# Attention sums by TensorE products, transposed expert values and norms on GpSimd in an eight-layer kernel

### Which function is being tuned?

```python
def _layernorm(x, axis=-1, eps=1e-05):
    m = jnp.mean(x, axis=axis, keepdims=True)
    v = jnp.var(x, axis=axis, keepdims=True)
    return (x - m) / jnp.sqrt(v + eps)

# layer 1, cross-attention: 16 heads of 8; layer 2 has the same with rotary
# positions, no bias and no mask, and a plain softmax
scores = jnp.einsum('bhqd,bhkd->bhqk', Q, K) * scale + bias
e = jnp.exp(scores - m)
attn = e / (1.0 + jnp.sum(e, axis=-1, keepdims=True))
out = jnp.einsum('bhqk,bhkd->bhqd', attn, V) ... @ W_o.T

# layer 1, experts: 8 attentions with their own weights; each token
# takes the two experts with the highest probability, weighted by gates
def expert_step(acc, params):
    q, k, v = ...                      # (B, 16 heads, S, 8)
    p = jax.nn.softmax(jnp.einsum('bhqd,bhkd->bhqk', q, k) * scale, axis=-1)
    o = jnp.einsum('bhqk,bhkd->bhqd', p, v)
    o = o.transpose(0, 2, 1, 3).reshape(B, S, E) @ ow.T + ob_
    return (acc + o * g[..., None], None)
```

### What does the change do?

Norms: POOL adds epsilon and raises to the power of -0.5; ACT's square root and DVE's reciprocal go. POOL's clearing of buffers comes after the norm of its layer. Cross-attentions: keys are spread over eight heads in 64 rows, by POOL alone; sums come from PE products with a matrix of ones, into the bank of the value product; DVE inverts 128x128 sums and multiplies the turned output once. In layer 1, DVE adds half of the bias. Experts: probabilities are scaled on POOL by gate over sum before they are turned; the value product has its operands swapped, so its output is turned already; DVE masks each slot, and sixteen output products per tile add the slots.

```diff
-                order.link(v.reciprocal(rstd[:, 4 * j:4 * j + 4], rstd[:, 4 * j:4 * j + 4]))
...
-        def norm_scalar(a, n):
...
-                a.activation(rstd[:, 4 * j:4 * j + 4], MV[:, 4 * j:4 * j + 4, 1], ACT.Sqrt, bias=W("eps"))\
+        def norm_pool(g, n):
...
+                g.tensor_scalar(shifted[:, half], MV[:, half, 1], EPS, None, ALU.add).then_inc(own_pool, 1)
+                g.wait_ge(own_pool, 2 * n + j + 2)
+                g.tensor_tensor(rstd[:, half], shifted[:, half], minus_half[:, 0:4], ALU.pow).then_inc(std_ready, 1)
+            g.wait_ge(std_ready, 2 * n + 2)
...
         def attend_tensor(pe, A):
...
-                            ins = pe.matmul(bank[S_BANK[half]][SEQ * b:SEQ * b + SEQ, :],
-                                            QT[:, q0 + SEQ * b:q0 + SEQ * b + SEQ],
...
+                            rows = slice(SEQ * half, SEQ * half + SEQ)
+                            ins = pe.matmul(bank[S_BANK[half]][SEQ * b:SEQ * b + SEQ, :],
+                                            QT[rows, q0 + SEQ * b:q0 + SEQ * b + SEQ],
+                                            A.keys[rows, i, b].rearrange("p h k -> p (h k)"),
...
+                    if A.biased:
+                        pe.matmul(bank[O_BANK][:, P:2 * P], W("ones", rows=1), W("ones", rows=1),
+                                  start=True, stop=False)
+                    for j in (0, 2, 4, 6, 1, 3, 5, 7):
+                        at = 1024 * (g % 2) + P * j
+                        ins = pe.matmul(bank[O_BANK][V_COLS * (j // 2):V_COLS * (j // 2 + 1), P:2 * P],
+                                        W("sum_cols", V_COLS * (j % 2), V_COLS), PTB[:, at:at + P],
+                                        start=(j % 2 == 0 and not A.biased), stop=(j % 2 == 1))
                     ins.then_inc(a_pv, 1)
...
         def attend_scalar(a, A):
...
-                    for h in range(POOL_HEADS, HEADS):
-                        ins = a.mul(A.keys[:, g % RING_K, :, h, :], keys, W("head_rows", h, 1))
...
-                    a.copy(OTB[:, P * (g % 2):P * (g % 2) + P], bank[O_BANK][:, 0:P]).then_inc(a_ots, 1)
...
         def attend_vector(v, o, A):
...
-                        v.tensor_reduce(sums[half], probs[:, 8 * half:8 * half + 8], AX.X, ALU.add)\
...
-                            o.link(v.tensor_scalar(sums[half], sums[half], 1.0, None, ALU.add))
-                        v.reciprocal(sums[half], sums[half]).then_inc(a_inv, 1)
...
-                    v.scalar_tensor_tensor(probs[:, 8:16], probs[:, 8:16], gated,
...
+                            o.link(v.tensor_tensor(scores, scores, bias1[:, i, 8:16, :], ALU.add))
...
+                    v.reciprocal(inverse, bank[O_BANK][:, P:2 * P]).then_inc(a_inv, 1)
+                    v.wait_ge(a_inv, g + 1)
...
+                    v.tensor_tensor(OTB[:, P * (g % 2):P * (g % 2) + P], bank[O_BANK][:, 0:P], inverse, ALU.mult)\
...
         def attend_pool(gp, A):
...
-                    shape = [P, 2, POOL_HEADS, SEQ]
...
-                    gp.tensor_tensor(probs, probs, r[:, :, None].to_broadcast([P, 8, SEQ]), ALU.mult)\
...
+                shape = [P, 2, PAIRS_H, SEQ]
+                gp.tensor_tensor(A.keys[:, i], keys[:, :, None, :].to_broadcast(shape),
...
         def l1f_vector(v, o):
...
+                    v.tensor_scalar(pair_w[u % 2], inv, pair_gates[:, at:at + 1], None, ALU.mult).then_inc(m_w, 1)
...
-                    v.tensor_tensor(here, bank[3 + u % 2][:, :].rearrange("p (h s k) -> p h s k", h=4, s=2)[:, :, 1],
-                                    here, ALU.add).then_inc(m_both, 1)
+                    for s_ in range(2):
+                        ins = v.tensor_tensor(slot_outs(u, s_),
+                                              bank[3 + u % 2][:, :].rearrange("p (h s k) -> p h s k", h=4, s=2)[:, :, s_],
+                                              pick_t[:, s_, SEQ * b:SEQ * b + SEQ][:, None, :]
+                                              .to_broadcast([P, 4, SEQ]), ALU.mult)
...
-                    v.tensor_tensor(pair_o[u % 2].rearrange("p (g d) -> p g d", d=HEAD_DIM),
...
         def l1f_tensor(pe):
...
-                        ins = pe.transpose(bank[3 + u % 2][:, P * j:P * j + P], pair_o[u % 2][:, P * j:P * j + P],
-                                           ident)
...
-                        ins = pe.matmul(bank[3 + u % 2][:, P * j:P * j + P], pair_pt[u % 2][:, P * j:P * j + P],
-                                        vbd[:, q % 2, b % 4, 4 * (u % 2) + j, :], start=True, stop=True)
+                        ins = pe.matmul(bank[3 + u % 2][:, P * j:P * j + P], vbd[:, q % 2, b % 4, 4 * (u % 2) + j, :],
+                                        pair_pt[u % 2][:, P * j:P * j + P], start=True, stop=True)
...
         def y_tensor(pe, t):
...
-                ins = pe.matmul(y, mt_all[:, j, :], W("e_o", P * j, P), start=False, stop=(j == PAIRS_H - 1))
+                for s_ in range(2):
+                    ins = pe.matmul(y, mt_all[s_][:, j, :], W("e_o", P * j, P), start=False,
+                                    stop=(j == PAIRS_H - 1 and s_ == 1))
...
+        def expert_pool(g):
...
+                    g.tensor_tensor(probs, probs, pair_w[u % 2][:, :, None].to_broadcast([P, 8, SEQ]), ALU.mult)\
+                        .then_inc(m_norm, 1)
```

More of the change, by code:

```diff
@@ L112, in build @@
         rstd = sb("rstd", TILES)
+        shifted = sb("var_eps", TILES)
+        minus_half = sb("minus_half", 4)
         rowmax = sb("rowmax", HEADS)
@@ L614, in build @@
         S_BANK, PT_BANK, O_BANK, PJ_BANK, Y_BANK = (0, 1), (2, 3), 4, (5, 6), 7
+        inverse = SCR[:, 8192:8192 + P]
         def attend_tensor(pe, A):
             for s in range(A.n + lead_out + 1):
[L619 to L629, removed]
                 i = s - lead_s
@@ new lines, in attend_tensor @@
+                    if g > 0:
+                        pe.wait_ge(a_sub, 2 * g)
+                    for b in range(2):
+                        for half in range(2):
+                            rows = slice(SEQ * half, SEQ * half + SEQ)
+                            ins = pe.matmul(bank[S_BANK[half]][SEQ * b:SEQ * b + SEQ, :],
+                                            QT[rows, q0 + SEQ * b:q0 + SEQ * b + SEQ],
+                                            A.keys[rows, i, b].rearrange("p h k -> p (h k)"),
+                                            start=not A.biased or half == 1, stop=True)
+                            if b == 1:
+                                ins.then_inc(a_s, 1)
@@ L640, in attend_tensor @@
+                i = s - lead_t
+                if 0 <= i < A.n:
+                    g = A.first + i
                     for half in range(2):
+                        pe.wait_ge(a_exp, 2 * g + half + 1)
                         if g > 0:
[L642 to L647, removed]
@@ L648, in attend_tensor @@
-                        for b in range(2):
-                            ins = pe.matmul(bank[S_BANK[half]][SEQ * b:SEQ * b + SEQ, :],
-                                            QT[:, q0 + SEQ * b:q0 + SEQ * b + SEQ],
-                                            A.keys[:, g % RING_K, b, 8 * half:8 * half + 8, :]
-                                            .rearrange("p h k -> p (h k)"), start=not A.biased, stop=True)
-                        ins.then_inc(a_s, 1)
+                            pe.wait_ge(a_pt[half], g)
@@ L654, in attend_tensor @@
+                        for j in range(4):
+                            at = 1024 * (g % 2) + HALF * half + P * j
+                            ins = pe.transpose(bank[PT_BANK[half]][:, P * j:P * j + P], PB[:, at:at + P], ident)
+                        ins.then_inc(a_t, 1)
                 i = s - lead_pv
@@ L696, in attend_scalar @@
         def attend_scalar(a, A):
-            for s in range(A.n + lead_pv + 1):
+            for s in range(A.n + lead_t + 1):
                 i = s - 1
@@ L796, in attend_vector @@
                         v.wait_ge(a_s, 2 * g + half + 1)
+                        if A.biased and half == 1:
+                            o.link(v.tensor_tensor(scores, scores, bias1[:, i, 8:16, :], ALU.add))
                         v.tensor_reduce(m, scores, AX.X, ALU.max).then_inc(a_max, 1)
-                    if g >= 2:
-                        v.wait_ge(a_t, 2 * (g - 1))
-                    for half, (probs, scores, m) in enumerate(parts):
+                        if g >= 2 and half == 0:
+                            v.wait_ge(a_t, 2 * (g - 1))
                         v.wait_ge(a_max, 2 * g + half + 1)
@@ new lines, in attend_vector, with attend_pool @@
+                    v.wait_ge(a_pv, g + 1)
+                    v.reciprocal(inverse, bank[O_BANK][:, P:2 * P]).then_inc(a_inv, 1)
+                    v.wait_ge(a_inv, g + 1)
+                    if g >= 2:
+                        v.wait_ge(a_out, g - 1)
+                    v.tensor_tensor(OTB[:, P * (g % 2):P * (g % 2) + P], bank[O_BANK][:, 0:P], inverse, ALU.mult)\
```

(95 more changed lines are left out.)

171 lines of the change are left out of this document (40 added, 131 removed).

### What did one profiled run look like?

How to read it: one execution, slowest core, us unless ns; L and a number is a source line. 1 busy time by engine, 2 the same in 40 slices (tenths; PEclk the granted TensorE clock), 3 DMA queues, 4 the chain that set the end, 5 groups by cost and what they waited for, 6 DMA issues and landing times. The chain is left out here.

```text
span 621.3 us, 8870 instructions
## 1 busy us (share of the span) xinstructions
PE 482.0 (78%) x3148; PEld 326.0 (52%) x3150; DVE 422.4 (68%) x1240; ACT 278.1 (45%) x627; POOL 114.6 (18%) x65
## 2 busy tenths in 40 slices
PE   5555858899718978998998987767848899785866
PEld 3334644344405557687786786424435347564635
DVE  4658951999682368869779786549964576569553
ACT  2347624465313745483673542247732332254331
POOL 1005523555280000000000000168600000101000
PEclk9767985999856789999999998879975899976769
DMA  8500000000000000000000000000010000000001
GB/s 333 225 0 2 1 1 0 1 2 1 2 1 1 1 1 0 1 2 1 1 2 1 1 1 2 0 1 2 1 36 1 0 1 1 1 1 1 1 1 34
DMA packets 5055, 10.27 MB, mean 17 GB/s; under 512 B 530, under 2 KB 3730, under 8 KB 4628
## 3 DMA queue, kind: packets, MB, share of 16 engines
q1 hardware_dynamic: 5012, 9.71, 4.2%
HBM read 9.19 MB, written 0.52 MB: 16 GB/s over the span
## 5 line engine op out<-in xcount | busy, mean ns | idle before, releaser
L938 PE MATMUL bank<-HT,pack 128*128 128x256 f32 x128 | 41.1, 417 | 9.4 <-DVE scratch L972 4.9
L215 PE MATMUL bank<-pack,H 128*128 128x128 f32 x56 | 16.7, 436 | 36.7 <-DVE H L202 36.5
L1299 POOL TENSOR_TENSOR KT<-scratch 128x512 f32<-128x512 f32 x2 | 2.5, 1265 | 216.7 <-DVE scratch L1290 216.7
L1030 DVE TENSOR_REDUCE rowmax<-bank 128x8 f32<-128x512 f32 x32 | 22.0, 686 | 26.6 <-PE bank L1151 26.4
L1177 PE MATMUL bank<-scratch,probsT 128*128 128x128 f32 x256 | 35.2, 282 | 1.8 <-ACT probsT L1227 1.1
L1177 PEld LDWEIGHTS bank<-scratch,probsT 128*128 128x128 f32 x256 | 32.7, 194 | 6.9 <-issue 3.7
L753 ACT ACTIVATE probs<-probs 128x512 f32<-128x512 f32 x32 | 19.6, 630 | 35.1 <-DVE probs L802 35.1
L797 DVE TENSOR_REDUCE rowmax<-bank 128x8 f32<-128x512 f32 x32 | 20.8, 683 | 20.7 <-PE bank L649 20.7
L1151 PE MATMUL bank<-KBD,scratch 128*128 128x128 f32 x256 | 33.8, 275 | 0.0
L215 PEld LDWEIGHTS bank<-pack,H 128*128 128x128 f32 x56 | 9.6, 178 | 45.1 <-issue 31.0
L1233 ACT COPY QT<-bank 128x256 f32<-128x256 f32 x32 | 11.9, 373 | 46.0 <-PE bank L1159 46.0
(11 more groups left out here) (322 smaller groups left out, 1232.4 us busy)
## 6 DMA issues: line engine op xcount, KB each, us to landing
pack<-in_pack SPq DMA_DIRECT2D x1, 2048.0 KB, 10.8
pack<-in_pack SPq DMA_DIRECT2D x1, 1736.0 KB, 15.3
pack<-in_pack SPq DMA_DIRECT2D x1, 1163.5 KB, 18.2
pack<-in_pack SPq DMA_DIRECT2D x1, 576.5 KB, 5.3
X<-in_x SPq DMA_DIRECT2D x1, 512.0 KB, 4.4
ctxT<-in_ctxt SPq DMA_DIRECT2D x1, 512.0 KB
pack<-in_pack SPq DMA_DIRECT2D x1, 512.0 KB, 11.6
QT<-in_ctx SPq DMA_DIRECT2D x1, 512.0 KB
```

The costliest lines, as they stand in the source:

```text
L215: ins = pe.transpose(bank[banks[t // 4]][:, P * (t % 4):P * (t % 4) + P], src(t), ident)
L938: ins = pe.matmul(out[:, 0:2 * P], W("e_k" if kind == "K" else "e_q", P * i, P), HT[:, 2 * P * q:2 * P * q + 2 * P], start=True, stop=True)
L1030: o.link(v.tensor_reduce(m, scores, AX.X, ALU.max))
```

### How fast was the old version?

| What | Value |
|---|---|
| time, median of 3 (range) | 621.99 us (621.5 to 623.11) |
| profiled execution's time / span | 623.08 us / 621.3 us |
| granted clock, mean | 0.879 |
| busy: PE, DVE, ACT, POOL | 482.0, 422.4, 278.1, 114.6 us |
| cross-attention of layer 1, first to last score product's start | 102.7 to 158.0 us |
| expert units, first to last value product's start | 234.9 to 387.7 us |
| cross-attention of layer 2, first to last score product's start | 411.9 to 447.4 us |
| DVE busy, 120 to 150 us / 255 to 345 us / 420 to 450 us | 29.34 of 30 / 75.50 of 90 / 29.40 of 30 us |
| PE busy in the same stretches | 28.30 / 84.18 / 24.65 us |
| POOL's key spreading (L819), layer 1 | 8 instructions, 2.77 us each |
| loads of an ACT table at the square root (L208) | 8, 1.283 us each |

### Did it help?

Change in run time: -3.3%.

The kernel after takes 601.65 us (median; 599.79 to 602.3) against 621.75 us, a ratio of 0.9668 with a 95% interval of 0.9641 to 0.9694. The profiled execution's span is 600.4 us. The forecast was 588 us with 571 to 606 as its range: the time lies inside, but the gain is 20 us where 34 were forecast.

A forecast was written before the change was run, and what follows sets the result against it. VectorE was taken to pace both cross-attentions and share the expert units with TensorE. Gains of 11 and 3 us (layer 1), 4 (layer 2), 9 (experts) and 9 less 2 (norms) sum to 34: 588 us, likeliest 571 to 606.

The forecast's parts named there:

- small additions to the sums: Layer 1's cross-attention: two VectorE additions a tile, 1.4 us each, drawn out while GpSimd spreads keys for 2.77 us, go.
- The forecast's claim on the pace: Cross-attentions: VectorE sets the pace of both; layer 1's takes about 7 us a tile.
- the half of the bias: Layer 1's cross-attention: new VectorE work of 0.69 us, as other passes of that width.
- The forecast's sum for VectorE: Layer 1's cross-attention: VectorE comes to 5.4 us a tile, taken as 5.7 with new waits on TensorE.
- the forecast of 11 us in the tiles: Layer 1's cross-attention: about 11 us less over eight tiles, besides 3 for a shorter pipeline.
- 4 were forecast: Layer 2's cross-attention: the reciprocal eats most of the gain, 5.1 becomes 4.8 us, 4 us less with the filling.
- the step that failed: Expert units, 5.0 us each: VectorE 0.3 us less, TensorE loses its wait on VectorE; 9 us less over 32 units.
- the guess: Norms: two small GpSimd operations, about 0.6 us, replace a 1.28 us table load in each of eight and all reciprocals.
- The 2 us for clearing: Norms: 2 of 9 us gained go back, as the clearing that stretches the scaling to 2.55 us starts with it.
- The way to a slower kernel: Eleven norms with GpSimd powers of some 2 us a half, expert units held by GpSimd's pass: 630 us; slower 0.05.

### Why was the prediction right in its range and too high in its gain?

The main cause of the measured 20 us is the cross-attentions: with the old attentions put back and all else new the kernel takes 625.47 us, 23.8 us more than the kernel after. The norms are worth some 4 us (605.63 us with the old ones), and the expert change costs 3.5 us (598.18 us with the old one). The three do not add exactly; they overshoot the 20 us by about 4. Of the 23.8 us, 21.0 lie in the two attentions themselves and 3.1 in the unchanged part of the expert layer ahead of its units, which took 55.7 instead of 52.6 us with the old attentions before it, at a mean granted clock of 0.66 instead of 0.74.

**The attentions: right in the sum, and somewhat larger than forecast (23.8 us against 18).** The forecast said that VectorE sets the pace, that small additions to the sums are drawn out while GpSimd spreads keys, and that the change takes them away. The change did so, and layer 1's attention fell by 15.4 us where 14 were forecast. What it got right for the wrong reason is the price: a mean of 1.40 us stood for one addition a tile at 2.4 to 2.5 us and one at 0.12, in six of the eight tiles. The view of that line has minimum, median and maximum in ns:

```profile
L772 DVE TENSOR_SCALAR rsum<-rsum x16: 118/140/2524, 111.1 to 162.2; 128x8 f32<-128x8 f32 x16
```

And the additions are not the cause by themselves. With them left out of the kernel before, the scaling that follows took 2.18 us in place of 0.18, and the time fell by 7 us only; with a scalar_tensor_tensor in place of the addition and no scaling, the kernel took 633.52 us. What these runs show held is a `tensor_scalar` or a `scalar_tensor_tensor` that takes all its data from buffers in on-chip memory and starts while GpSimd works on such buffers. Not every operation of that kind is: VectorE's sum over 128x512 probabilities, which reads such a buffer too, took 0.68 to 0.69 us in all 32 cases of the kernel before, also where GpSimd was spreading keys all the while (at 422.4 us). The new attention has no such operation in its loop: its additions, reciprocals and products read banks of TensorE's results. The Trainium skill, "SBUF — State Buffer", section "SBUF: two separate sides", says that VectorE and GpSimd share a port pair under an exclusive lock, taken by whichever starts first, and counts among VectorE's operations those with two inputs from that memory and those in a two-port mode. For operations with two inputs the traces agree, with GpSimd's scaling at 1.49 us behind VectorE's 0.75 in one kernel, and at 1.04 us ahead of VectorE's 1.30 in the other; whether the additions ran in a two-port mode no run here shows.

The forecast's claim on the pace was too simple, though. TensorE was busy 28.3 of 30 us in the middle of layer 1's attention, next to VectorE's 29.3, so VectorE's savings alone had little room. The forecast counted the half of the bias that moved to VectorE as a cost of 0.69 us; on TensorE that half stood 1.1 us long, and TensorE's work fell by about 1.0 us a tile in all (7.0 to 6.0). TensorE, busy 39.2 of 40.7 us, now sets the 6.1 us a tile. No run made this move alone, so its share of the gain is worked out from the busy times and not shown. The forecast's sum for VectorE doesn't come out of its own terms either: about 7 us less 5.3 and 2.3 more is 4.0 and not 5.4, while VectorE was busy 22.3 of 30 us there, about 4.5 us a tile. That the forecast of 11 us in the tiles came near the measured 1.4 us in each of eight tiles is in part luck. In layer 2 the gain was 7.5 us where 4 were forecast: a tile fell from 5.1 to 4.2 us and not to 4.8; 0.3 of that is the reciprocal, estimated at 1.25 us and measured at 0.95, and the cause of the rest is open.

**The experts: the step that failed.** The forecast took 0.3 us off VectorE's work in each of 32 units and called that 9 us. VectorE's work did fall as said, 129.6 to 120.0 us over the stretch, yet the stretch grew from 165.7 to 168.6 us. What it had wrong was that VectorE's saving would shorten the unit: TensorE has 1049 matmul instructions in the stretch before and after, busy 147 and 149 us. The transposes that left had been spread over the units; the output products that came make one stretch of 3.84 us a tile, where it was 2.05. VectorE's masks for the next tile wait for the end of that stretch, and the projection pieces stand behind it. The timeline of the kernel after shows one such stretch (start, length, engine, line; what ended an idle time in brackets):

```profile
261.01 0.48 PE L1147 MATMUL bank<-out_bias,H 8*128 8x128 f32 x2
...
261.84 0.69 DVE L1013 TENSOR_TENSOR pair_probs<-bank,rowmax 128x512 f32<-128x512 f32 x1
...
264.87 0.39 PE L1150 MATMUL bank<-pack,probsT 128*128 128x128 f32 x2
...
265.10 0.60 PE L904 MATMUL bank<-HT,pack 128*128 128x256 f32 x2
...
265.37 0.42 DVE L1025 TENSOR_TENSOR QT<-bank,probs 128x256 f32<-128x256 f32 x1 [2.83 <-PE bank L1150]
...
265.73 0.95 ACT L922 ACTIVATE KBD<-bank,pack 64x256 f32<-64x256 f32 x2 [4.38 <-PE bank L904]
```

From 261.0 to 265.3 us TensorE makes output products; VectorE ends its work at 262.5 and stands for 2.83 us, ScalarE for 4.38, and both then have their pieces to do at once. Cutting the stretch in two gave 595.58 us, and mixing the order of the pieces besides gave 585.49 us with the same operations. With the old expert arithmetic the mixed order took 594.13 us, so the new arithmetic is worth 8.6 us beside it. So the 0.3 us were there to be had, but not in this order of work. That GpSimd's new pass lies in the chain was not the reason: without it the kernel takes 601.02 us.

**The norms: the mechanism right, its size wrong.** The forecast took 1.28 us of table load off eight norms and guessed 0.6 us for GpSimd's two operations, 7 us net of 2 us set aside for clearing. The run with the old norms gives some 4 us, with intervals that overlap. The term that failed is the guess: the power of 128x4 takes 1.04 us and the addition 0.23. So the wait from the fourth aggregate to the first scaling fell by only 0.2 to 0.4 us in the seven norms that had a load on the way, 2.1 us in all, and rose by 1.0 us in each of two others; the eighth load had been done ahead of its norm. What the norms did gain lies in the expert layer, where the second norm no longer queues behind ScalarE's copies (5.6 to 1.7 us), which the forecast had not seen.

The 2 us for clearing were not too few. From the first start to the last end, the eight scalings became longer in layer 0 (2.4 to 4.0 us) and in the last attention (2.4 to 3.5), but shorter in the expert layer (10.9 to 8.6), where clearing had held them before too. Moving the clearing away from the scaling gives 592.80 us, 8.9 us less than the kernel after, and most of that, 6.1 us in the expert layer, is a hold that the kernel before had as well.

Loads of tables also came back elsewhere. The trace has 18 before and 8 after, but one of the 8 stands in front of the first copy of layer 0, which waits for it, and one in layer 3's attention at its own square root, where ScalarE still stands 0.6 us behind it; before, the load at a norm's square root had come ahead of both. Each takes 1.28 us. The Trainium skill, "ScalarE: Activation LUTs", section "What ACT_TABLE_LOAD costs", gives 1283 ns for a load of any set; the rows show the same 1283 ns. Its total for a switch of sets, about 2.66 us with a drain, does not show here: a norm with a load on the way waited 2.05 us and one without 0.71, a difference of 1.34 us.

**Range and chances.** The way to a slower kernel, a power of 2 us together with experts held up by the GpSimd pass, did not come: the power is half that and the pass is free. The range reached up to 606 us, and the forecast sum without the gains of experts and norms is 604. That the time fell inside is in part luck: the experts came out 12.5 us worse than forecast (3.5 lost where 9 were to be gained) and the norms some 3, and the attentions, by the run with the old ones 5.8 us better, made up for a part.

### What carries over to other kernels?

A saving on one engine is worth its price only in a stretch where that engine has no slack and the others have: compare the busy time of all engines over the stretch, and count what a change does to the engine next in line, here TensorE with 1049 matmul instructions in the expert units before and after, and busy 28.3 of 30 us in the attention that VectorE was said to pace. When a change gathers spread work into one block, look for the waits that must now pass the end of the block, and cut the block or reorder what stands behind it before the change is judged. When a small VectorE operation shows a mean many times its like, look at its minimum and maximum and at what GpSimd runs at that moment; taking that operation away may only hand the hold to the next one.

### What did the runs show of the hardware that was not expected?

GpSimd's power of 128x4 takes 1.04 us, as long as its product of 128x512 (1.04 us), while its addition of 128x4 takes 0.23. A VectorE reciprocal of 128x128 from a bank takes 0.95 us against 0.20 for 128x8, less than the slope from four to eight columns (35 ns) had promised. And the hold between VectorE and GpSimd goes both ways: VectorE's product in front lengthens GpSimd's from 1.04 to 1.49 us, and GpSimd's in front lengthens VectorE's from 0.75 to 1.30 us, while a VectorE sum over 128x512 (0.69 us) is not lengthened when GpSimd spreads keys.
